# Three moves in the loop over the experts of a transformer layer: a store ahead of a gather, a small Silu to the front, the end of a list one block later

## The diff under test

In the tail block GpSimd sends the last block's results before it gathers the next tail's rows (it was the other way round). In the super block ScalarE's one-column Silu on `warm` comes before the first split of weights, not after `finish_last`. On VectorE `end_list` runs after the fourth `rest_of_super`, not after the third (the `else` takes the case i = 3, SUP being 4).

```diff
             def tail_block(e, t):
+                send_last(e + 1 + t)
                 gather_tail(e + 1 + t)
-                send_last(e + 1 + t)
...
+                act.activation(warm[:, :], warm[:, :], ACT.Silu)
                 split(0)
                 split(1)
                 finish_last(e + t0)
-                act.activation(warm[:, :], warm[:, :], ACT.Silu)
                 split(2)
...
                         keep_weights(e + 1)
                     elif i < SUP - 1:
                         list_part(after, i + 1)
-                    if i == SUP - 2:
+                    else:
                         end_list(after)
```

## The computation

```python
x = x + _L0_ffn_ref(_layernorm(x), gate_weight, gate_up_proj, down_proj, similarity)
# in _L0_ffn_ref, with E = 64, TOP_K = 8, H = 1024, F_INT = 384:
rerouted = mapping[top_idx]                      # 8 experts for each token
flat_e = rerouted.reshape(-1)
order = jnp.argsort(flat_e)
tok = order // TOP_K
xs = x[tok]
gu = lax.ragged_dot(xs, jnp.swapaxes(gate_up_proj, 1, 2), group_sizes)
gate, up = jnp.split(gu, 2, axis=-1)
hact = jax.nn.silu(gate) * up
y = lax.ragged_dot(hact, jnp.swapaxes(down_proj, 1, 2), group_sizes)
out = jnp.zeros_like(x).at[tok].add(y * w[:, None])
```

## The kernel as it stood

| what | value |
|---|---|
| time, median of 3 runs | 7860.98 us (7857.78 to 7863.89) |
| profiled execution | 7857.78 us, span 7856.2 us |
| TensorE matmul | 7249.5 us busy, 92% of the span |
| VectorE, ScalarE, GpSimd | 4038.7, 3578.2, 1745.9 us busy |
| TensorE's wait for `gu_lo` (L1972) | 44.2 us in 64 waits |
| ScalarE table loads at L1793 and L1820 | 64 each, 1283 ns each |
| ScalarE `warm` Silu (L1820) | 64, 202 to 205 ns each |
| VectorE `end_list` (L1891, L1893) | 0.48 and 0.69 us |
| TensorE `turn_h` (L1724) | 93, three in each tail block: 31 tail blocks |

### Profiler output for the unedited kernel

The page is one execution under the profiler, slowest core; times in us unless marked ns, Lnnn a source line. Parts: engine busy times, 40 slices in busy tenths (PEclk is TensorE's granted clock), DMA queues, the critical chain, the costliest instruction groups (busy, mean ns, idle before and its releaser), DMA issues.

```text
span 7856.2 us, 127734 instructions
## 1 busy us (share of the span) xinstructions
PE 7249.5 (92%) x39855; PEld 6147.3 (78%) x39856; DVE 4038.7 (51%) x8063; ACT 3578.2 (46%) x6728; POOL 1745.9 (22%) x1646
## 2 busy tenths in 40 slices
PE   8997997997996988986699999999999999999999
PEld 7887886886885777875588888888888888888887
DVE  6666666666665443345544444444444444444444
ACT  5665665665665221120244444444444444444444
POOL 1111111111110000000233333333333333333333
PEclk9998998998998999997799999999999999999999
DMA  1101111111112212121456555565555665555555
GB/s 58 34 25 47 30 33 43 34 30 42 29 33 66 70 65 81 62 67 41 114 161 163 158 157 159 158 180 156 158 159 156 162 180 158 158 160 157 160 158 147
DMA packets 286466, 826.59 MB, mean 105 GB/s; under 512 B 35873, under 2 KB 103457, under 8 KB 286113
## 3 DMA queue, kind: packets, MB, share of 16 engines
q0 software_dynamic: 98928, 365.58, 20.0%
q1 hardware_dynamic: 187184, 456.61, 17.2%
HBM read 615.37 MB, written 206.70 MB: 105 GB/s over the span
## 4 chain that ended last, share of the span: by engine, by line
PE 47%; issue 2%; DVE 1%; ACT 1%; ACTq 1%; POOL 0%; DMA 0%; DVEq 0%; POOLq 0%
PE ps_gu L1612 10%; PE ps_gu L1614 10%; PE ps_gu L1613 10%; PE ps_y L1612 4%; PE ps_y L1614 4%; PE ps_y L1613 4%; PE ps_xe L1632 3%; PE ps_xe L1641 1%; PE ps_l L1621 1%; ACTq L1482 1%; DVE gu_lo L1972 1%; ACT gu_hi L1793 1%; PE ps_h L1724 0%; DVE logits L1886 0%; ACT xtail_hi L1765 0%
## 5 line engine op out<-in xcount | busy, mean ns | idle before, releaser
L1612 PE MATMUL ps_gu<-xs_hi,gu_hi 128*128 128x512 f32 x3072 | 1223.1, 398 | 44.2 <-DVE gu_lo L1972 44.2
L1614 PE MATMUL ps_gu<-xs_hi,gu_lo 128*128 128x512 f32 x3072 | 1204.7, 392 | 0.0
L1613 PE MATMUL ps_gu<-xs_lo,gu_hi 128*128 128x512 f32 x3072 | 1200.6, 391 | 0.0
L347 PE MATMUL ps_qkv<-w_hi,xt_hi 128*128 128x384 f32 x1920 | 708.4, 369 | 52.1 <-DVE v L637 51.9
L1612 PEld LDWEIGHTS ps_gu<-xs_hi,gu_hi 128*128 128x128 f32 x3072 | 577.6, 188 | 188.4 <-DVE gu_lo L1972 72.0
L1591 POOL TENSOR_TENSOR dn_lo<-raw_w,dn_hi 128x512 fp32r<-128x512 f32 x384 | 484.9, 1299 | 912.9 <-ACT dn_hi L1793 912.9
L1614 PEld LDWEIGHTS ps_gu<-xs_hi,gu_lo 128*128 128x128 f32 x3072 | 577.2, 188 | 129.1
L1613 PEld LDWEIGHTS ps_gu<-xs_lo,gu_hi 128*128 128x128 f32 x3072 | 578.0, 188 | 120.2
L707 DVE TENSOR_TENSOR pt_lo<-ps_t,pt_hi 128x512 fp32r<-128x512 f32 (+3 forms) x768 | 425.4, 554 | 448.4 <-ACT pt_hi L556 435.8
L347 PE MATMUL ps_qkv<-w_hi,xt_lo 128*128 128x384 f32 x1920 | 650.5, 339 | 0.0
L347 PE MATMUL ps_qkv<-w_lo,xt_hi 128*128 128x384 f32 x1920 | 648.6, 338 | 0.0
(11 more groups left out here) (304 smaller groups left out, 16426.9 us busy)
## 6 DMA issues: line engine op xcount, KB each, us to landing
raw_w<-w_gu SPq DMA_DIRECT2D x384, 512.0 KB
raw_w<-w_down SPq DMA_DIRECT2D x192, 512.0 KB
w_raw<-wqkv SPq DMA_DIRECT2D x260, 192.0 KB, 2.6
out<-residual SPq DMA_DIRECT2D x36, 512.0 KB, 2.6
probs<-x SPq DMA_DIRECT2D x32, 512.0 KB, 3.4
attn_out<-out_t POOLq DMA_DIRECT2D x128, 128.0 KB, 2.2
residual<-x SPq DMA_DIRECT2D x32, 512.0 KB, 4.1
stage<-attn_out SPq DMA_DIRECT2D x32, 512.0 KB, 5.2
```

Of the source, the lines that this page charges most:

```text
L347: mm = pe.matmul(out, xs[:, k, a], ws[:, k, :], start=(n == 0), stop=(n == 3 * HB - 1))
L1612: pe.matmul(out, a_hi, w_hi, start=first, stop=False)
L1613: pe.matmul(out, a_hi, w_lo, start=False, stop=False)
L1614: return pe.matmul(out, a_lo, w_hi, start=False, stop=last)
```

## Expected

The prediction took TensorE to bound the experts' stage, so only its waits count: 7861 + 6 (Silu) + 4 (list) + 40 (gather) = 7911 us; predicted time 7905 us, range 7864 to 7940 us.

## On the chip

The kernel now needs 1.5% more time.

The changed kernel takes 7976.90 us (median of 4 runs, 7974.31 to 7977.77) against 7861.64 us before: ratio 1.0147, 95% interval 1.0134 to 1.0161. It is 115 us slower, outside the forecast range.

What follows compares the result with a forecast made beforehand.

Steps and rivals of the forecast that it cites:

- the end of the list on VectorE: Before each expert's first remainder: operations of 0.48 and 0.69 us plus loop head nearly fill 2.10 us idle; about 4 us longer.
- A rival cause, ScalarE's table load beside it: List-only follow-up, VectorE's load of starts: without the Silu moved, load 0.3 to 0.8 us, near 7885 us; no chance given.
- The gather behind the scatter: Tail blocks: gathered rows land at 6032.8 to 6034.1, TensorE wants them at 6032.0; new wait 1.3 us in 31 blocks, 40 us.
- The way out that the prediction named: Tail blocks: gather and scatter overlap on 16 DMA engines; with earlier starts from the removed load, 7850 us; chance of faster 0.07.
- The small Silu: ScalarE, start of each expert: Silu ahead of the first split costs about 0.1 us, 64 times, 6 us longer.
- the removed load is off the path: ScalarE, each expert: the 1.28 us table load that goes stands behind the first split, where ScalarE has slack.

## Afterwards

### Why the prediction was wrong in size

The direction was right, and 7905 us with a range of 7864 to 7940 us was too low: 7976.9 us was measured.

- **The main cause of the slowdown is the end of the list on VectorE, and it was mis-sized by more than ten times.** The prediction said that its two operations fit almost into VectorE's 2.10 us of idle time before the first remainder of an expert and cost about 4 us in all. Moved alone they cost 68 us (7931.96 against 7863.89 us). The step that failed gave VectorE a loop head of 0.98 us, like ScalarE's. In the kernel before, VectorE's loop head (two loads of values of `starts`, and register work) took 1.9 us, hidden behind ScalarE's table load and first copy, so of the 2.10 us only about 0.2 us were free; "idle" there only meant that no arithmetic ran. (By the prediction's own figures, 0.48 + 0.69 + 0.98 against 2.10 us, the list would have cost even less than 4 us, under 2.) With the list's 1.2 us ahead of it the head came out of hiding, and it grew to 2.4 us. TensorE's wait went from 0.60 to 2.25 us at 32 of the 33 starts that follow an expert without a tail block: 53 us in the whole change.
- **The load of the loop's bounds meets a scatter, which the prediction did not have.** Pushed back by the list, the first load in VectorE's loop head begins 2.6 us after GpSimd started its third scatter of the expert, and takes 1.33 us, not 0.33. With that scatter replaced in the changed kernel by a transfer of one element the load took 0.32 us, the wait 1.2 us, and the whole kernel 7914.4 instead of 7976.9 us. A rival cause, ScalarE's table load beside it, fell: without the scatter that table load was still there and VectorE's load was fast, and with the list alone moved it came 0.25 us later and VectorE's load was as slow.
- **TensorE's clock was not in the sum.** The prediction added up waits and took the matmuls as they were. Fifteen times the granted clock fell to half (1.2 instead of 2.4 GHz) for 3.4 us, about the end of waits of 2.2 us or more: about 26 us, an estimate from half of that time. Waits of 0.6 us before the change, of up to 1.8 us with the order of the tail block alone, and of 1.2 us without the third scatter had none behind them.
- **The gather behind the scatter was right.** The prediction took 1.3 us in each of 31 tail blocks, 40 us; the trace has 42.2 us, and the order alone cost 34 us. One reading was a little off: TensorE started on these rows at 6031.84, not at 6032.0, which lies within the spread of the estimate. The mechanism was right: with a transfer of one element in the scatter's place, in the same order, the kernel took 7860.9 us, against 7861.95 us for the kernel before beside it. The way out that the prediction named, gather and scatter overlapping on the DMA engines so that the rows are there in time, did not happen. The Trainium skill, DMA: Bandwidth & Descriptors, section on SWDGE vs HWDGE vs iDMA, states that one software queue is allocated for GpSimd's transfers and that a DMA engine drains its ring packet by packet. By that rule the gather stands behind the scatter, and the trace agrees: its first packet came 3.2 us after its issue with the scatter ahead and 1.7 us after it without, and its last was over after 5.6 us against 4.0 us (medians of 31 tail blocks).
- **The small Silu had the wrong sign.** The prediction added 6 us for it, 0.1 us in each start; moved alone it gained 12 us (ratio 0.9985, 0.9976 to 0.9994). The step that failed left out the semaphore instructions that stood ahead of the first table load and now run beside it; ScalarE's first copy comes 0.1 to 0.2 us sooner. In the whole change most of that gain is lost: at the starts without a tail VectorE arrives last, and only the others fell, from 0.53 to 0.45 us. That the removed load is off the path fits: TensorE's waits before the first products of an expert fell by 9 us, which is all of the gain within its interval. The Trainium skill, ScalarE activation tables: per-element evaluation and per-set limits, section on table sets in the compiler and the runtime, states that the back end places the loads block by block. The trace agrees: 64 loads, one for each pass of the loop, stayed at the head of the super block, each of 1.28 us.

The parts alone sum to 34 - 12 + 68 = 90 us, and the whole to 115 us. The waits in the traces suggest where most of the 25 us between them lie: the gather waits 5 us longer than alone, the Silu's gain of 12 us shrinks to about 2, and there are two more stretches at half clock (3 us). The rest, some 7 us, is not settled; no run puts two of the moves together.

### What to carry to other kernels

A gap in a profile's busy rows is not free time: before work is moved into it, read what the sequencer does there (the loop head, loads of registers, semaphores) from the chain of waits, on that engine and not on another. Ask also what the moved instruction will now coincide with, and behind which transfer of the same queue a gather that the bounding engine needs will stand. A wait of TensorE that grows is to be priced with the clock that may fall behind it; in this kernel that was about a fifth of the loss.

### What the runs showed of the hardware beyond that

- VectorE's sequencer needed 0.30 to 0.33 us to load one value of `starts`, but 0.6 to 0.8 us when the load began 2.0 us after the start of GpSimd's indirect scatter, and 1.30 to 1.35 us when it began 2.6 us after it; begun 1.3 or 4.3 us after, it took 0.3 us. The scatter's own packets begin 2.1 us after its start and run until about 5.8 us, so a load in the midst of them was fast and only those about their beginning were slow. ScalarE's and TensorE's loads of the same values took 0.3 us nearly always (128 of 129 and 127 of 128 in the changed kernel), but none of them began between 1.1 and 4.7 us after such a scatter, so this does not show that VectorE is special. Four of GpSimd's own loads in that kernel, begun 0.1 to 1.6 us after its gather, took 0.43 to 1.17 us. Why a load in that place is held up is open.
- A gather queued behind a scatter-add of 0.5 MB on GpSimd's queue began to move 3.2 us after its issue, and 1.7 us after it behind a transfer of one element.
- Not every long wait cost clock: of 32 waits of 2.2 or 2.3 us in the changed kernel 14 had a stretch at half clock at or behind their end, and 13 of 32 with the end of the list moved alone. Which of them have one is open.
